# New slot tables for the first three steps of a transformer-layer kernel, one normalized block kept in its own buffer, and the first keys sent by head over two queues

## The chip, the cores and the metric

The kernel runs on one core of a Trainium2 chip. Its time is the device time in microseconds (us) of one execution; the figure given for a kernel is the median of several. The core has five engines that run in parallel, each through its own list of instructions in program order: TensorE (PE, with its weight loads shown as PEld), VectorE (DVE), ScalarE (ACT), GpSimd (POOL) and SyncE (SP), which here only issues DMAs. ACT issues a few DMAs too. The engines wait for each other on semaphores.

## The reference

For 16 sequences of 512 rows with 256 features, the kernel computes one transformer layer: attention with low-rank queries and keys, then a feed-forward part whose weights are rounded to -1, 0 and 1.

```
x = x + attn(layernorm(x))
x = x + ffn(layernorm(x))

attn: c_q = h @ W_DQ + b_DQ;  c_kv = h @ W_DKV + b_DKV          # 256 -> 32
      q = [c_q @ W_UQ + b_UQ, c_q @ W_QR + b_QR]                # 8 heads, 128 + 32
      k = [c_kv @ W_UK + b_UK, h @ W_KR + b_KR]                 # the last 32 shared by all heads
      v = c_kv @ W_UV + b_UV
      softmax(q k^T / sqrt(160)) @ v,  then @ W_O + b_O
ffn:  Wq = clip(round(W / (mean|W| + 1e-5)), -1, 1)
      relu(x @ Wq1.T + b1) @ Wq2.T + b2                         # 256 -> 1024 -> 256
```

## The kernel before, in words

The up-projections of queries and keys are folded into one matrix at the start, so that the scores of a head are a product of a 98-row operand `CQX`/`CQS` (the latent query, as a rounded part and a rest) and a 98-row operand `KS` (the keys of a head, likewise, and two rows for a bias called `g`). The maximum of each score row is found first (product `bMX`, PE, L1126; `reduce_max` into `shift`, DVE, L855), goes as ten more rows into `CQS`, and then the scores are computed once more, turned (product `bST`, PE, L1105), and exponentiated (`E`, ACT, L653). POOL sums the exponentials over the key tiles (`esum`, L569), PE forms the value product (`bU`, L1089) and the sums (`bL`, L1080), DVE divides.

The work on the sequences is a pipeline of steps, s = -2 to 17, one sequence entering per step, and each step has 32 slots, n = 0 to 31. In slot n of step s, PE makes the n-th score product of sequence s and one maximum product of sequence s or s + 1, seven slots ahead. Every other task stands at a slot given by tables: `TASKS_A` for the tasks that prepare a sequence (X0, X1: the normalized rows turned by PE, L1157, and copied by ACT to `xT`, L714; K: latent query and keys, L1162, then ACT L716 to L724 and DVE L931 to L937; G0, G1: the keys of heads 0 to 3 and 4 to 7 into `gst`, L1169, L745, L943; V: the values, L1173; R: the maxima turned and copied into `CQS`, L1177, L733), `TASKS_F` for the feed-forward part (T, H, Y) and the output projection (O0, O1, L1193), `V_AT` for what DVE does, `S_AT` for the normalization on ACT. Steps -1 and 0 have tables of their own (`FIRST_A`, `FIRST_V`, `FIRST_S`), since parts of the pipeline are empty there and one-time work on weights runs beside it. `FIRST_MX[s]` is the slot from which a step makes two maximum products per slot until it has caught up with the seven-slot lead.

Step -2 is the preparation of the weights and of sequence 0, and it ends with the first keys: twelve DMAs from `gst` to `KS`, six issued by SP (L437) and six by ACT (L707), and the two rows of `g`, which go through a buffer in HBM (`gscr`, L474 and L442). Step -1 holds the 32 maxima of sequence 0 and the preparation of sequence 1. Step 0 holds the scores of sequence 0, the maxima of sequence 1, and the eight groups of "turns" of the feed-forward weights (PE L1063, ACT L636), whose rounding is `clip` on DVE (L818 to L825) at the end of step -1. Step 1 has 39 maxima: the 32 of sequence 2 and seven of sequence 3. From step 2 on all steps have the same tables.

In the maxima of sequence 0, four PSUM banks are used in turn; from sequence 1 on, two. The score products use two banks. X, K, G, V and R of all steps share the bank `bGA`, each waiting until the one before it has been read (`ga_free`).

Of the kernel before, what the change touches and what calls it, by code (L numbers as in the profile page):

```python
# [5 lines left out]
F32 = mybir.dt.float32  # L6
# [75 lines left out]
def layer_kernel(nc, x, W_DQ, b_DQ, W_UQ, b_UQ, W_DKV, b_DKV, W_UK, b_UK, W_UV, b_UV, W_QR, b_QR, W_KR, b_KR,  # L82
# [25 lines left out]
    with ctx:  # L108
# [146 lines left out]
        clip_done = sem("clip_done")  # L255
# [55 lines left out]
        SCALE_AT, CLIP_AT, TURN_AT = 20, 28, 4  # L311
        WARM = 3
# [91 lines left out]
        def _(sp):  # L404
# [56 lines left out]
            def step(st):  # L461
                s = st.s
                if st.mx:
                    p = 1 - st.par

                    sp.wait_ge(ga_free, a_index(st, "G1") + 1)
                    key_rows(p, 1)
                    keys(p, 1)
                    sp.dma_start(CQS[p][0:3 * DC, :].bitcast(F32), CQX[p][0:3 * DC, :].bitcast(F32)).then_inc(cqs_in, 16)
                if st.a:  # L470
# [3 lines left out]
                    sp.dma_start(gscr[st.par].rearrange("a h s -> h a s"), grow[DC:DC + H, :, :].bitcast(F32)).then_inc(g_sent, 16)  # L474
# [34 lines left out]
        def _(pool):  # L509
# [73 lines left out]
        def _(act):  # L583
# [54 lines left out]
            def step(st):  # L638
                s = st.s
                if s == -2:  # L640
                    query_weights()
                for n in range(SLOTS):
# [45 lines left out]
            def normalize(s, i):  # L688
# [11 lines left out]
            def first_keys(st, task, p):  # L700
# [549 lines left out]
```

## Time and profile before

| | |
|---|---|
| median of 3 runs | 879.11 us (878.48 to 879.38) |
| the profiled execution, its own time | 879.54 us |
| its span, first to last instruction | 877.7 us |
| PE busy | 839.5 us (96%) |
| DVE, POOL, ACT busy | 708.9, 648.7, 506.4 us (81%, 74%, 58%) |
| granted TensorE clock over the span | 0.973 of full |

Busy time is the share of the span in which an engine has an instruction in work; for PE it says nothing on whether it works at its full pace. The granted clock of a stretch is 1.00 for 2.4 GHz and 0.50 for 1.2 GHz. In a row of the timeline, the first number is the start in us, the second the duration, then engine, line, output and input; a count ("x4") merges neighbours of one kind. A bracket says how long the engine stood idle before the row and what released it.

### The profile page before, as it was taken

To read this page: it belongs to the slowest core of one execution; us is meant where nothing else is said; L and a number is where in the kernel's file an instruction comes from. 1 tells how busy PE (TensorE), PEld (TensorE's weight loads), DVE (VectorE), ACT (ScalarE), POOL (GpSimd) and SP (SyncE) were. 2 spreads that over 40 slices of the span, in tenths; PEclk is the share of its full clock that TensorE was granted. 3 is DMA by queue.
4 is the path that set the end of the run, shared out by engine and by line. 5 is a ranking of instruction groups with operands and counts; after the bars stand their busy time and mean duration, and the time that the engine had idled before them with its cause. 6 is when DMAs were issued, how large, how long until landed. Compare 5 with 4: busy or idle time off the path is not lost.

```text
span 877.7 us, 13891 instructions
## 1 busy us (share of the span) xinstructions
PE 839.5 (96%) x4774; PEld 573.2 (65%) x4774; DVE 708.9 (81%) x1356; ACT 506.4 (58%) x921; POOL 648.7 (74%) x597
## 2 busy tenths in 40 slices
PE   6777998999999999999999999999999999999998
PEld 4444454666777767666777767666677767665667
DVE  4797467979898898979898898979798898875455
ACT  4546546665756565655756565655757556546521
POOL 2006666978887896978887887978887887879962
PEclk9769879999999999999999999999999999999999
DMA  7331312213131313222131413223121313101101
GB/s 228 85 79 31 87 46 64 69 51 83 31 105 47 111 47 85 72 57 80 42 95 42 112 47 91 67 59 86 51 83 38 110 46 86 47 19 31 46 16 37
DMA packets 51063, 59.39 MB, mean 68 GB/s; under 512 B 9553, under 2 KB 36497, under 8 KB 50929
## 3 DMA queue, kind: packets, MB, share of 16 engines
q1 hardware_dynamic: 49456, 57.62, 24.3%
q10 hardware_dynamic: 1536, 0.89, 0.5%
q8 instruction: 38, 0.62, 0.3%
q14 instruction: 33, 0.26, 0.1%
HBM read 21.25 MB, written 8.91 MB: 34 GB/s over the span
## 4 chain that ended last, share of the span: by engine, by line
PE 86%; DVE 7%; ACT 3%; POOL 2%; issue 1%; DMA 1%; SPq 0%; ACTq 0%; POOLq 0%
PE bST L1105 14%; PE bMX L1126 13%; PE bU L1089 13%; PE bL L1080 4%; PE bGA L1162 3%; DVE shift L855 3%; PE bU L1193 3%; PE bGF L1220 3%; PE bL L1206 3%; PE bGF L1193 3%; PE bGF L1217 3%; PE bL L1209 3%; PE bGF L1206 2%; PE bGF L1209 2%; PE bGA L1157 2%; PE bU L1217 2%
## 5 line engine op out<-in xcount | busy, mean ns | idle before, releaser
L653 ACT ACTIVATE E<-bST 128x512 f32<-128x512 f32 x512 | 289.0, 595 | 293.0 <-PE bST L1105 291.4
L855 DVE TENSOR_REDUCE shift<-bMX 128x1 fp32r<-128x512 f32 x496 | 329.8, 682 | 55.8 <-PE bMX L1126 52.2
L569 POOL TENSOR_TENSOR esum<-esum,E 128x512 f32<-128x512 f32 x256 | 321.9, 1288 | 14.3 <-ACT E L653 13.9
L569 POOL TENSOR_TENSOR esum<-E 128x512 f32<-128x512 f32 x128 | 161.7, 1293 | 91.6 <-ACT E L653 91.6
L1105 PE MATMUL bST<-CQS,KS 106*128 106x512 f32 x512 | 219.8, 435 | 3.1 <-ACT E L653 2.3
L1126 PE MATMUL bMX<-KS,CQX 98*128 98x512 f32 x496 | 215.1, 439 | 6.0 <-DVE shift L855 4.7
L1105 PEld LDWEIGHTS bST<-CQS,KS 106*128 106x128 f32 x512 | 97.5, 191 | 79.5 <-issue 42.0
L1126 PEld LDWEIGHTS bMX<-KS,CQX 98*128 98x128 f32 x496 | 96.1, 195 | 41.7 <-DVE shift L855 25.6
L1089 PE MATMUL bU<-E,V 128*32 128x512 f32 x1024 | 119.2, 606 | 0.0
L540 POOL TENSOR_TENSOR vareps<-mv,epsc 128x4 f32<-128x4 f32 x32 | 6.6, 207 | 98.6 <-DVE mv L845 98.6
L1089 PEld LDWEIGHTS bU<-E,V 128*32 128x32 f32 x1024 | 30.3, 111 | 70.6 <-issue 58.9
L1220 PE MATMUL bGF<-w2T,hl 128*128 128x256 f32 x240 | 58.4, 282 | 0.4 <-DVE hl L906 0.4
L1217 PE MATMUL bGF<-w2T,hh 128*128 128x256 f32 x240 | 58.3, 281 | 0.2 <-DVE hh L958 0.2
L573 POOL TENSOR_TENSOR hl<-w1nat,hh 128x512 fp32r<-128x512 f32 x32 | 41.0, 1282 | 10.1 <-ACT hh L759 10.1
L1220 PEld LDWEIGHTS bGF<-w2T,hl 128*128 128x128 f32 x240 | 45.2, 188 | 1.9 <-DVE hl L906 0.6
L1217 PEld LDWEIGHTS bGF<-w2T,hh 128*128 128x128 f32 x240 | 45.3, 189 | 1.6 <-DVE hh L958 0.4
L1206 PE MATMUL bL<-yh,w1T 128*128 128x512 f32 x116 | 45.9, 396 | 0.3 <-ACT w1nat L757 0.2
L1209 PE MATMUL bL<-yl,w1T 128*128 128x512 f32 x116 | 45.9, 395 | 0.0
L943 DVE SCALAR_TENSOR_TENSOR gst<-bGA,bG,gst 128x512 fp32r<-128x512 f32 x31 | 23.1, 747 | 21.1 <-ACT gst L745 21.1
L578 POOL TENSOR_TENSOR x<-x,b2row 128x1024 f32<-128x1024 f32 x16 | 38.2, 2389 | 2.2 <-ACT yln L661 2.2
L661 ACT ACTIVATE yln<-x,nmr,rstd 128x256 f32<-128x256 f32 x64 | 34.7, 591 | 8.7 <-POOL nmr L545 8.3
L553 POOL TENSOR_TENSOR x<-x,battn 128x1024 f32<-128x1024 f32 x16 | 38.4, 2400 | 0.0
(236 smaller groups left out, 1518.2 us busy)
## 6 DMA issues: line engine op xcount, KB each, us to landing
KS<-gst SPq DMA_DIRECT2D x372, 64.0 KB, 2.3
x<-in_L_attn_h_t SPq DMA_DIRECT2D x17, 512.0 KB, 3.9
out<-w1nat SPq DMA_DIRECT2D x64, 128.0 KB, 1.8
xg<-in_L_attn_h_t SPq DMA_DIRECT2D x15, 512.0 KB, 4.1
CQS<-CQX SPq DMA_DIRECT2D x16, 192.0 KB, 2.5
E<-in_L_attn_W_O SPq DMA_DIRECT2D x1, 1024.0 KB
w1nat<-in_L_ffn_W SPq DMA_DIRECT2D x1, 1024.0 KB, 9.6
KS<-gst ACTq DMA_DIRECT2D x12, 64.0 KB, 2.1
```

What stands on the lines that cost most here:

```text
L569: g.tensor_tensor(esum[:, j, :], first, E[:, (q + kt) % NE, j, :], ALU.add).then_inc(es_done, 1)
L573: g.tensor_tensor(hl[:, f, :], hid[:, i, :], hh[:, f, :], ALU.subtract).then_inc(hla_done, 1)
L653: a.activation(E[:, q % NE, j, :], ST[n % 2][:, :], ACT.Exp, scale=SCALE).then_inc(e_done, 1)
L855: v.reduce_max(shift[b % 2][:, m % NT, KM + m // NT:KM + m // NT + 1], mx_bank(b, m)[0][:, :], AX.X).then_inc(mx_done, 1)
L1089: last = mm(U[j * DC:(j + 1) * DC, :], V[p][:, kt, :], E[:, (g * NT + kt) % NE, j, :], start=(kt == 0), stop=(kt == NT - 1))
L1105: mm(ST[n % 2][:, :], KS[st.par][:, gr * G + j, kt * P:(kt + 1) * P], CQS[st.par][:, :], start=True, stop=True).then_inc(st_full, 1)
L1126: mm(bk[:, :], CQX[b % 2][:, t * P:(t + 1) * P], KS[b % 2][0:KM, head, :], start=True, stop=True).then_inc(mx_full, 1)
L1193: last = mm(bk[:, t * D:(t + 1) * D], un[:, gr, q], M[:, gr, :], start=(gr == 0), stop=(gr == NG - 1))
L1206: mm(bk[:, :], w1T[:, k, f], yh[:, k, :], start=(k == 0), stop=False)
L1209: last = mm(bk[:, :], w1T[:, k, f], yl[:, k, :], start=False, stop=(k == KD - 1))
L1217: mm(bk[:, 0:D], hh[:, f, q], w2T[:, f, :], start=(f == tiles[0]), stop=False)
L1220: last = mm(bk[:, 0:D], hl[:, f, q], w2T[:, f, :], start=False, stop=(f == tiles[-1]))
```

## The change

- Steps -1, 0 and 1 get new tables: own slots for PE's and ACT's tasks (`FIRST_A`), for DVE's (`FIRST_V`) and for the normalization (`FIRST_S`); step 1 had the general tables before. `FIRST_MX` is 2, 4, 0 for steps -1, 0, 1, where it was 0, 4, 2.
- In step -2, X1 goes to the score bank `bST1` and no longer waits until X0 has been copied from `bGA`. The copies `RK` and `bkT` of the turned key weights move from ACT to DVE. The statistics of sequence 1 stand on DVE ahead of the key weights.
- The normalized sequence 1 is written over its own input in `x2_0`, where it went to `xg` before.
- The first keys are sent head by head, split otherwise over SP and ACT, and the two rows of `g` of sequence 0 go straight from `xg` to `KS`; `gscr` is written after them.
- PE makes twelve products of 128x32 that nothing reads before the first weights are there, and one more between two groups of turns, where it made three of 128x128.
- The turns of the feed-forward weights start at slot 6 of step 0 (4 before), the scale at slot 18 of step -1 (20), the rounding at slot 24 (28), and the first turns wait for the rounding of `w1` alone.

```diff
-FIRST_A = {-1: {0: "G1", 1: "V", 3: "X0", 5: "X1", 8: "K", 14: "G0", 26: "R"},
-           0: {1: "G1", 6: "V", 9: "X0", 11: "X1", 14: "K", 18: "G0", 29: "R"}}
+FIRST_A = {-1: {0: "G1", 4: "X0", 5: "X1", 8: "V", 9: "K", 20: "G0", 25: "R"},
+           0: {1: "G1", 8: "V", 12: "X0", 14: "X1", 15: "K", 18: "G0", 26: "R"},
+           1: {1: "G1", 6: "V", 8: "X0", 10: "X1", 13: "K", 17: "G0", 26: "R"}}
-FIRST_V = {-1: {"G1": (0, 1), "K": (9, 1), "G0": (15, 0)},
...
+FIRST_V = {-1: {"G1": (1, 0), "K": (10, 0), "G0": (21, 0)},
...
-FIRST_S = {-1: {"ln a": 1, "ln b": 1}, 0: {"ln a": 7, "ln b": 8}}
...
+FIRST_S = {-1: {"ln a": 4, "ln b": 4},
+           0: {"ln a": 8, "ln b": 10},
+           1: {"ln a": 4, "ln b": 5}}
...
-FIRST_MX = {-1: 0, 0: 4, 1: 2}
+FIRST_MX = {-1: 2, 0: 4, 1: 0}
...
-        SCALE_AT, CLIP_AT, TURN_AT = 20, 28, 4
-        WARM = 3
+        SCALE_AT, CLIP_AT, TURN_AT = 18, 24, 6
+        WARM = (12, 1, 0, 0)
...
+        def x_bank(st, task):
+
+            return ST[1] if st.s == -2 and task == "X1" else GA
...
-                for j in range(2):
-                    for k in range(3):
-                        sp.dma_start(KS[0][k * DC:(k + 1) * DC, j, :].bitcast(F32),
-                                     gst[0][j * DC:(j + 1) * DC, k % 2, :].bitcast(F32)).then_inc(k_first[j], 16)
-                    if j == 0:
-                        sp.wait_ge(g_sent, 16)
-                        sp.wait_ge(mask_done[0], 1)
-                        sp.dma_start(KS[0][3 * DC:KM, 0:G, :].bitcast(F32), gscr[0, :, 0:G, :]).then_inc(k_first[0], 16)
+                for j, k in ((0, 1), (1, 0), (1, 1), (1, 2), (3, 0), (3, 1)):
+                    sp.dma_start(KS[0][k * DC:(k + 1) * DC, j, :].bitcast(F32),
+                                 gst[0][j * DC:(j + 1) * DC, k % 2, :].bitcast(F32)).then_inc(k_first[j], 16)
+
+            def first_rows():
+
+                sp.wait_ge(mask_done[0], 1)
+                for a in range(2):
+                    sp.dma_start(KS[0][3 * DC + a:3 * DC + a + 1, 0:G, :].bitcast(F32),
+                                 grow[DC:DC + G, a, :].bitcast(F32)).then_inc(k_first[0], 16)
...
-                if s == -1:
-                    act.wait_ge(g_sent, 16)
                 for t in (2 * i, 2 * i + 1):
-                    last = a.activation(xln[:, t, :], src[:, t, :], ACT.Identity, bias=nmr[:, 0, t:t + 1],
+                    last = a.activation(src[:, t, :], src[:, t, :], ACT.Identity, bias=nmr[:, 0, t:t + 1],
                                         scale=rstd[:, 0, t:t + 1])
...
-                for j in range(2, G):
-                    for k in range(3):
-                        act.dma_start(KS[p][k * DC:(k + 1) * DC, gr * G + j, :].bitcast(F32),
-                                      gst[gr][j * DC:(j + 1) * DC, k % 2, :].bitcast(F32)).then_inc(arrived(j), 16)
+                last_two = [(j, k) for j in range(2, G) for k in range(3)]
+                for j, k in ((0, 0), (0, 2), (2, 0), (2, 1), (2, 2), (3, 2)) if p == gr == 0 else last_two:
+                    act.dma_start(KS[p][k * DC:(k + 1) * DC, gr * G + j, :].bitcast(F32),
+                                  gst[gr][j * DC:(j + 1) * DC, k % 2, :].bitcast(F32)).then_inc(arrived(j), 16)
...
+                v.tensor_copy(RK, tk)
+                v.tensor_copy(bkT, tb[1]).then_inc(rk_done, 1)
...
+                        dve.wait_ge(nm_done[0], 1)
+                        dve.wait_ge(x1_in, 16)
+                        ln_stats(x2[0], 0, 1, range(NT), True)
                         key_weights()
...
+            def keep_busy(times):
+
+                for i in range(times):
+                    mm(GF[:, 0:DC], ident[:, :], ident[:, 0:DC], start=True, stop=True)
+
             def query_weights():
+                pe.wait_ge(cst, 2)
+                keep_busy(WARM[0])
                 pe.wait_ge(cst, 6)
-
-                for i in range(WARM):
-                    mm(GF[:, 0:P], ident[:, :], ident[:, :], start=True, stop=True)
...
-                    pe.wait_ge(clip_done, 4 if i < 4 else 6)
+                    pe.wait_ge(clip_done[i // 4], 2 * (i // 4) + 2)
```

What the tables do to the lists of instructions is shown at three places. First, DVE at the end of step -2 and the start of step -1. `gst1` is the second group of keys of sequence 0 (heads 4 to 7), `shift0` its maxima, `x2_0` sequence 1. Before:

```order
L804 TENSOR_SCALAR nb1<-bGF 128x8
L838 BN_STATS stats<-x2_0 128x6 x4
L843 MEMSET carrier 1x1
L845 BN_AGGR mv<-stats 128x2 x4
L855 TENSOR_REDUCE shift0<-bMX0 128x1
L855 TENSOR_REDUCE shift0<-bMX1 128x1
L943 SCALAR_TENSOR_TENSOR gst1<-bGA,bG,gst1 128x512
L855 TENSOR_REDUCE shift0<-bU 128x1
L855 TENSOR_REDUCE shift0<-bGF 128x1
```

After the change:

```order
L821 TENSOR_SCALAR nb1<-bGF 128x8
L962 SCALAR_TENSOR_TENSOR gst1<-bGA,bG,gst1 128x512
L872 TENSOR_REDUCE shift0<-bMX0 128x1
L872 TENSOR_REDUCE shift0<-bMX1 128x1
L872 TENSOR_REDUCE shift0<-bU 128x1
L872 TENSOR_REDUCE shift0<-bGF 128x1
```

The statistics of sequence 1 are gone from here to an earlier place, and `gst1` now stands ahead of the first maximum.

Second, step 0 around task K. On ACT, `T2`, `CQX0` (twice) and `xg` are the four reads of K's result, `w2T` a turned weight tile, `E` an exponential. Before:

```order
L653 ACTIVATE E<-bST1 128x512
L716 ACTIVATE T2<-bGA,bkc 64x512
L720 ACTIVATE CQX0<-bGA,bkc 32x512
L721 ACTIVATE CQX0<-bGA,bkc 32x512
L724 ACTIVATE xg<-bGA,bkc 8x512
L636 ACTIVATE w2T<-bGF,wsum 128x512
L653 ACTIVATE E<-bST0 128x512
L653 ACTIVATE E<-bST1 128x512
```

After the change:

```order
L670 ACTIVATE E<-bST0 128x512
L731 ACTIVATE T2<-bGA,bkc 64x512
L735 ACTIVATE CQX0<-bGA,bkc 32x512
L736 ACTIVATE CQX0<-bGA,bkc 32x512
L739 ACTIVATE xg<-bGA,bkc 8x512
L670 ACTIVATE E<-bST1 128x512
L655 ACTIVATE w2T<-bGF,wsum 128x512
```

The four reads stand one exponential later, and the next `w2T`, which stood right behind them, has one exponential between. On PE, `bGF<-ident` is one turn of four, `bU<-E,V0` the value product. Before:

```order
L1126 MATMUL bMX1<-KS1,CQX1 128x512
L1063 MATMUL bGF<-ident,yln 128x128
L1063 MATMUL bGF<-ident,x2_1 128x128
L1063 MATMUL bGF<-ident,yln 128x128
L1063 MATMUL bGF<-ident,x2_1 128x128
L1105 MATMUL bST1<-CQS0,KS0 128x512
L1126 MATMUL bMX0<-KS1,CQX1 128x512
L1089 MATMUL bU<-E,V0 32x512 x16
L1105 MATMUL bST0<-CQS0,KS0 128x512
L1169 MATMUL bGA<-T2,A1 128x512
```

After the change:

```order
L1151 MATMUL bMX1<-KS1,CQX1 128x512
L1088 MATMUL bGF<-ident,yln 128x128
L1088 MATMUL bGF<-ident,x2_1 128x128
L1088 MATMUL bGF<-ident,yln 128x128
L1088 MATMUL bGF<-ident,x2_1 128x128
L1130 MATMUL bST1<-CQS0,KS0 128x512
L1151 MATMUL bMX0<-KS1,CQX1 128x512
L1114 MATMUL bU<-E,V0 32x512 x16
L1130 MATMUL bST0<-CQS0,KS0 128x512
L1195 MATMUL bGA<-T2,A1 128x512
L1196 MATMUL bGA<-T2,A2 128x512
L1151 MATMUL bMX1<-KS1,CQX1 128x512
```

The rows look alike, but the group of turns ahead of the product is the sixth of eight where it was the seventh: the one that waits for ACT's `w2T` behind the four reads of K now stands behind the product. K itself is in slot 15, one group of turns and one slot ahead of this piece, where it was in slot 14.

Third, PE at the start of step 1 (the first `CQS1` row). Before:

```order
L1105 MATMUL bST0<-CQS1,KS1 128x512
L1169 MATMUL bGA<-T2,A1 128x512
L1170 MATMUL bGA<-T2,A2 128x512
L1105 MATMUL bST1<-CQS1,KS1 128x512
L1089 MATMUL bU<-E,V0 32x512 x16
L1105 MATMUL bST0<-CQS1,KS1 128x512
L1126 MATMUL bMX0<-KS0,CQX0 128x512
L1126 MATMUL bMX1<-KS0,CQX0 128x512
```

After the change:

```order
L1130 MATMUL bST0<-CQS1,KS1 128x512
L1151 MATMUL bMX0<-KS0,CQX0 128x512
L1151 MATMUL bMX1<-KS0,CQX0 128x512
L1130 MATMUL bST1<-CQS1,KS1 128x512
L1195 MATMUL bGA<-T2,A1 128x512
L1196 MATMUL bGA<-T2,A2 128x512
L1151 MATMUL bMX0<-KS0,CQX0 128x512
L1151 MATMUL bMX1<-KS0,CQX0 128x512
L1114 MATMUL bU<-E,V0 32x512 x16
L1130 MATMUL bST0<-CQS1,KS1 128x512
L1151 MATMUL bMX0<-KS0,CQX0 128x512
```

Four maximum products now stand ahead of the long value product. From step 2 on the lists are the same as before.

## Rows read from the trace of the kernel before

**Rows 1.** Stages: busy us (count) of PE, PEld, DVE, ACT, POOL; granted clock; DMA.

```profile
29.40:57.30 27.90, 20.99 (x58) 13.29 (x58) 25.21 (x41) 12.92 (x22) 0.00 (x0) 0.65 0.38 94
57.30:105.70 48.40, 39.93 (x174) 23.25 (x174) 32.21 (x58) 29.78 (x54) 25.90 (x24) 0.92 0.22 56
105.70:161.00 55.30, 50.94 (x215) 28.07 (x216) 39.88 (x77) 28.99 (x53) 39.19 (x36) 0.85 0.21 57
161.00:210.00 49.00, 49.00 (x289) 34.31 (x288) 43.19 (x84) 30.34 (x57) 40.69 (x38) 1.00 0.27 71
```

**Rows 2.** Timeline of PE, step -2.

```profile
5.57 1.65 PE L983 MATMUL bGF<-ident 128*128 128x128 f32 x6 [5.57 <-POOL wsum L535]
...
12.38 1.11 PE L1157 MATMUL bGA<-ident,xg 128*128 128x128 f32 x4 [0.17 <-ACT xg L695]
14.18 1.12 PE L1157 MATMUL bGA<-ident,xg 128*128 128x128 f32 x4 [0.69 <-ACT xT L714]
...
17.03 3.75 PE L1162 MATMUL bGA<-xT,wk 128*128 128x512 f32 x4 [0.53 <-DVE wk L791]
```

**Rows 3.** Timeline of PE, first maxima products and K in step -1.

```profile
29.41 0.73 PE L1126 MATMUL bMX<-KS,CQX 98*128 98x512 f32 x2 [0.53 <-DMA KS<-gscr]
...
39.67 1.88 PE L1162 MATMUL bGA<-xT,wk 128*128 128x512 f32 x4
```

**Rows 4.** Timeline of ACT and its DMA queue, end of step -2.

```profile
25.24 4.09 ACTq L707 DMA_DIRECT2D KS<-gst  x6
...
30.14 0.69 ACT L745 ACTIVATE gst<-bGA,bG 128x512 fp32r<-128x512 f32 x1
30.71 2.07 ACT L695 ACTIVATE xg<-x,nmr,rstd 128x256 f32<-128x256 f32 x4
```

**Rows 5.** Timeline of DVE, start of step -1.

```profile
29.94 1.29 DVE L855 TENSOR_REDUCE shift<-bMX 128x1 fp32r<-128x512 f32 x2 [2.86 <-PE bMX L1126]
...
33.63 0.69 DVE L855 TENSOR_REDUCE shift<-bU 128x1 fp32r<-128x512 f32 x1 [1.74 <-PE bU L1126]
```

**Rows 6.** The chain that ended last, in order of time, step -1.

```profile
49.33 4.18 DVE shift L855 x7
...
53.78 1.79 DVE shift L855 x3
...
56.70 0.60 ACT CQS L733
```

**Rows 7.** Busy time and granted clock between changes of the clock.

```profile
44.90:61.70 16.80, 13.18 (x31) 8.64 (x32) 16.70 (x28) 5.82 (x12) 0.00 (x0) 0.50 0.32 81
61.70:84.80 23.10, 17.54 (x76) 10.55 (x74) 17.44 (x34) 15.18 (x28) 16.50 (x16) 1.00 0.18 44
...
119.60:130.80 11.20, 11.20 (x28) 7.27 (x28) 7.25 (x13) 3.79 (x8) 6.10 (x5) 0.54 0.01 1
```

**Rows 8.** Timeline of ACT, step 0, the exponential ahead of K's reads.

```profile
81.52 0.60 ACT L653 ACTIVATE E<-bST 128x512 f32<-128x512 f32 x1 [2.10 <-PE bST L1105]
```

**Rows 9.** Timeline of PE, step 0, turns and value product.

```profile
85.78 0.45 PE L1063 MATMUL bGF<-ident,yln 128*128 128x128 f32 x1 [3.31 <-ACT w2T L636]
...
87.65 2.66 PE L1089 MATMUL bU<-E,V 128*32 128x512 f32 x16
89.71 2.32 PE L1089 MATMUL bU<-E,V 128*32 128x512 f32 x20
```

**Rows 10.** Timelines of DVE and of PE, step 1.

```profile
105.74 0.47 PE L1105 MATMUL bST<-CQS,KS 106*128 106x512 f32 x1 [0.82 <-ACT E L653]
...
112.79 2.58 DVE L855 TENSOR_REDUCE shift<-bMX 128x1 fp32r<-128x512 f32 x4 [2.62 <-PE bMX L1126]
...
140.53 0.80 PE L1169 MATMUL bGA<-T,A 128*128 128x512 f32 x1 [2.21 <-DVE xg L937]
```

**Rows 11.** The chain that ended last: task O0 in steps 1 and 2.

```profile
126.75 3.41 PE bU L1193 x8
...
176.59 1.80 PE bU L1193 x8
```

More of the change, by code:

```diff
@@ L254, in layer_kernel @@
         scale_done = sem("scale_done")
-        clip_done = sem("clip_done")
+        clip_done = [sem(f"clip_done{i}") for i in range(2)]
         turn_full = sem("turn_full")
@@ L466, in step @@
                     sp.wait_ge(ga_free, a_index(st, "G1") + 1)
+                    if s == -1:
+                        sp.wait_ge(g_sent, 16)
                     key_rows(p, 1)
@@ L473, in step @@
                     wait(sp, ks_in[1], read)
-                    sp.dma_start(gscr[st.par].rearrange("a h s -> h a s"), grow[DC:DC + H, :, :].bitcast(F32)).then_inc(g_sent, 16)
+                    if s == -2:
+                        first_rows()
+                    if s > -2:
+                        sp.dma_start(gscr[st.par].rearrange("a h s -> h a s"), grow[DC:DC + H, :, :].bitcast(F32)).then_inc(g_sent, 16)
                     if -2 < s < NB - 3:
@@ L485, in step @@
                         first_keys()
+                        sp.dma_start(gscr[0].rearrange("a h s -> h a s"), grow[DC:DC + H, :, :].bitcast(F32)).then_inc(g_sent, 16)
                     else:
@@ L496, in step @@
                     if s == 0:
-                        sp.wait_ge(xln_done, 2)
+                        sp.wait_ge(ga_free, a_index(before(st), "X1") + 1)
                     if s == 1:
@@ L537, in norm @@
             def norm(which, b):
+                if which == 0 and b == 1:
+                    pool.wait_ge(xln_done, 1)
                 pool.wait_ge(mv_done[which], b + 1)
@@ L666, in step @@
                         if n == at + S_LATE.get(task, 0) and st.has_a(task):
+                            if s == -2 and task == "X0":
+                                latent_weights()
                             act_a_task(st, task, a_index(st, task))
                             if s == -2:
-                                if task == "X0":
-                                    latent_weights()
                                 if task == "G0":
@@ L713, in act_a_task @@
                 if task[0] == "X":
-                    a.activation(xT[:, int(task[1]), :], GA[:, :], ACT.Copy).then_inc(ga_free, 1)
+                    a.activation(xT[:, int(task[1]), :], x_bank(st, task)[:, :], ACT.Copy).then_inc(ga_free, 1)
                 elif task == "K":
@@ L817, in clip @@
                 dve.wait_ge(scale_done, 2)
[L818 removed]
+                v.tensor_scalar(w1n, w1n, grec[:, 0:1], -1.0, ALU.mult, ALU.max).then_inc(clip_done[0], 1)
                 for w in w2n:
[L820 to L823 removed]
+                    v.tensor_scalar(w, w, grec[:, 1:2], -1.0, ALU.mult, ALU.max).then_inc(clip_done[1], 1)
+                dve.wait_ge(clip_done[0], 1)
+                v.tensor_scalar(w1n, w1n, 1.0, MAGIC, ALU.min, ALU.add).then_inc(clip_done[0], 1)
+                dve.wait_ge(clip_done[1], 2)
                 for w in w2n:
[L825 removed]
+                    v.tensor_scalar(w, w, 1.0, MAGIC, ALU.min, ALU.add).then_inc(clip_done[1], 1)
             def inner_weights(n):
@@ L881, in dve_task @@
                             output_weights(0)
-                            dve.wait_ge(x1_in, 16)
-                            ln_stats(x2[0], 0, 1, range(NT), True)
                 elif task in ("ln stats a", "ln stats b"):
@@ L994, in query_weights @@
                 last.then_inc(qr_turned, 1)
+                keep_busy(WARM[1])
             def latent_weights():
@@ L1020, in key_weights @@
                 last.then_inc(wg_full, 1)
+                keep_busy(WARM[3])
             def output_weights(part):
@@ L1119, in step @@
                         if b == 0 and head < G and t == 0:
-                            pe.wait_ge(k_first[head], (3 + (head == 0)) * 16)
+                            pe.wait_ge(k_first[head], (3 + 2 * (head == 0)) * 16)
                         elif m % (SLOTS // NG) == 0:
@@ L1148, in pe_a_task @@
             def pe_a_task(st, task, n):
-                if st.s != -2 or task != "G0":
+                if st.s != -2 or task not in ("G0", "X1"):
                     wait(pe, ga_free, n)
@@ L1155, in pe_a_task @@
                     k = int(task[1])
+                    src, to = x2[0] if st.s == -1 else xln, x_bank(st, task)
                     for t in range(NT):
-                        last = tr(GA[:, t * P:(t + 1) * P], xln[:, t, k * P:(k + 1) * P], ident[:, :])
+                        last = tr(to[:, t * P:(t + 1) * P], src[:, t, k * P:(k + 1) * P], ident[:, :])
                 elif task == "K":
```

16 lines of the change are left out of this document (1 added, 15 removed), and 8 rows, old and new, of the table FIRST_V.

## The prediction

> **What bounds the kernel now.** I read the busy time by stage first. From step 2 on, PE is busy in 49.00 of 49.00 us at the full clock [rows 1], and nothing in the change touches that part, so the whole question lies in the first 161 us. There PE is not the bound all the time: steps 0 and 1 take 48.40 and 55.30 us with PE busy in 39.93 and 50.94, at mean clocks of 0.92 and 0.85 [rows 1]. Step 1 has less to do than step 2 (no Y tasks) and takes 6.3 us longer. Step -1 takes 27.90 us, of which DVE is busy 25.21 [rows 1]: DVE bounds it. I then read the clock between its changes, and last the timelines and the chain of waits at the tasks that the new tables move.
>
> **Step -2 (to the first maxima product, 29.41).** X1 started 1.80 us after X0 because it waited for ACT's copy [rows 2]; straight behind it, it starts 0.9 later (four transposes in 1.11). Against that, X0 may start some 0.3 later, since DVE now makes the key copies as well, before those PE needs. I take 0.6 earlier for K. The direct rows of `g` and the split by head remove the wait for the DMA from `gscr`, but PE stood idle only 0.53 us for it, behind its own products [rows 3]. The first maxima product then starts 0.6 + 0.5 = 1.1 us earlier, at 28.3. The statistics moved on DVE lie ahead of the key weights, in an idle stretch, if the input of sequence 1 has landed by then; I cost them at nothing, and up to 1 us if not. The twelve fillers load a 128-wide weight twice each; six such loads took 1.65 us [rows 2], so 24 take at most 6.6, or about 5.4 if the loads alone count, and they start about 1.6: they end about 7 to 8, near the start of the first turn, at a cost of 0 to 0.6; I take 0.
>
> **Step -1 (to the first score product, behind ACT's `CQS` at 56.70).** DVE now takes `gst1` ahead of the first maximum. ACT must deliver its half, and ACT is held by six DMA issues of 4.09 us, then two copies, then `gst` at 30.14 [rows 4]. With K's 0.6 us all this ends 0.6 earlier: `gst1` on DVE runs 30.3 to 31.05, and the first maximum is read at 31.05, 1.1 us later than the 29.94 of before. DVE then lost 1.74 us of idle time right behind `gst1` [rows 5]; that is gone, because four products stand ready. What comes late next is X0 in slot 4: ACT's four normalizations (2.07 us, [rows 4]) end at 32.3, four transposes follow at the low clock, and m4 reaches DVE at 33.8, 0.4 us after m3 is read. X1 costs 0.5 more in the same way. In slot 9, K (1.88 us at the full clock, [rows 3]) stands before m14 with four banks as cover, 2.4 us of maxima: 0.9 lost. Sum: 31.05, 32 maxima at 0.60 (4.18 for seven, [rows 6]) = 19.2, three reads of K 2.3, `gst0` 0.7, the scales 0.25, the three waits 1.8: 55.3, against 55.57 before. So step -1 gives back nearly all of the front's gain. Then a new wait: `gst0` of sequence 1 was done by 49.3, where the next row starts [rows 6]; in slot 21 it is done at 52.9, and ACT's six issues behind it (4.1 us, [rows 4]) hold the queue to 57.1. `CQS` for slot 25 is queued behind them: it starts at 57.1 where it was 56.70, and the first score product waits for it. Net: +0.4 us. Bounds: -1.5 (no waits at K and X, and no queue) to +2.5 (K at the low clock: 3.75 instead of 1.88, [rows 2, 3]).
>
> **Step 0 (48.40 us).** (a) PE stood 3.31 us before the seventh turns for `w2T`, which was behind the four reads of K on ACT [rows 9]. In the new order the group before the product is the sixth, released by ACT before K, and the seventh stands behind the value product, which covers ACT's 2.8 us of reads. All 3.3 us go. (b) During that idle stretch the clock fell; the first half of the value product took 2.66 us for 16 [rows 9], where the second half ran 20 in 2.32. I take 1.2 us for it. (c) In slots 4 to 15, PE, ACT and DVE hold each other: PE busy 17.54, ACT 15.18, DVE 17.44 of 23.10 us [rows 7]. The normalization is now in slots 8 and 10 and X0 in 12, so that a slot never holds two long ACT tasks; the lockstep of two maxima per slot at 1.2 us gives 81.9 for the start of the product by my working, against 87.65: 1.5 us beyond (a) and (b), with ACT's wait of 2.10 [rows 8] as the place. R three slots earlier saves another 0.6 at the end. Ideal: 3.3 + 1.2 + 1.5 + 0.6 = 6.6. Every place where I let two engines run without friction is in (c); I take half of it and of R: 5.5. Bounds: 2 (the wait of (a) partly returns at K) to 8 (PE's and ACT's waits all gone). POOL's sums start later, behind the later normalization, but their use in slot 19 is covered by the value product.
>
> **Step 1 (55.30 us).** Two maxima per slot now start in slot 0 and not in slot 2, so DVE's idle 2.62 us before 112.79 [rows 10] is used while PE is in the value product, and the catching up ends in slot 7, not 11: task O0 stood 21.0 us behind the step's first score product (126.75 less 105.74, [rows 10, 11]), and comes to 18.0 by the count of DVE's 14 maxima and five other reads. That is 3.0. O0 itself ran at the low clock, 3.41 us against 1.80 one step later [rows 11], in a stretch granted 0.54 [rows 7]: 1.6 if the clock holds. K one slot further ahead of G0 takes 0.5 of the wait of 2.21 [rows 10]. Sum 5.1; as the clock is about an even bet here (PE still waits for DVE in slots 2 to 6), I take 4.5. Bounds: 1.5 to 7.5.
>
> **The sum.** 0.4 - 5.5 - 4.5 = -9.6. The profiled execution took 879.54 us, 1.84 more than its span, and 0.43 more than the median of 879.11. So 879.5 - 9.6 = 869.9 by its own time, 869.5 on the median's scale. All bounds together reach from 862 (-1.5, -8, -7.5) to 878 (+2.5, -2, -1.5).
>
> **A rule weighed.** K in step -2 took 3.75 us and the same four products 1.88 in step -1 [rows 2, 3], so PE was at 1.2 GHz until about 21 although it had been at work since 5.57; the column of the granted clock does not show this. The Trainium skill (TensorE: Matmul & The Clock Gate, Part 1: The HAM clock gate) says that the half rate is the idle default and that sustained activity releases it. By that rule fillers from 1.6 us on would have PE fast before X0. The trace speaks against it here: three fillers and the small products between 5.57 and X0 at 12.38 did not bring the full clock by K at 17.03, and the new fillers are of the same small kind.
>
> **The rivals.**
> 1. *The fillers wake the clock before X0.* X0, X1 and the small products save about 1.3 us, K 1.9 (3.75 less 1.88, [rows 2, 3]), all on the path to the first keys: 3.2 more. 866.5. For it: PE starts four us earlier. Against: see above. Chance 0.12.
> 2. *The stall only moves.* In step 0, ACT carries 15.18 us in 23.1 [rows 7] in uneven pieces; K's reads begin no earlier, since the exponential of slot 16 is now ahead of them, and step 1 falls to the low clock again. Then step 0 gives 2.5 and step 1 1.5: 875.5. Chance 0.17.
> 3. *Slower: the low clock lasts through step 0.* It was low from 44.9 to 61.7 though PE was busy 13.18 of 16.80 us, and rose where the first turns began [rows 7]. These begin two slots later now. If it stays low up to the product, the 17.54 us of full-clock work in the 23.10 become 35.1, 12 more; with the 9.6 gained that is +2.4: 881.9. It decides once more than about 15 us of that work is slow, since 5.6 us of idle time cover the rest. Against: two maxima per slot still start in slot 4. Chance 0.05.
> 4. *Nothing comes of it:* gains in step 0 and losses in step -1 cancel within 0.2%. Chance 0.04.
>
> My forecast has 0.62. A measurement of this kernel can tell about 0.2% (1.8 us) from no change. Faster: 0.62 + 0.12 + 0.17 less a little for the second rival's tail, 0.89; same 0.05; slower 0.06. The range, 863 to 877.5, takes in the first two rivals and leaves out the third.
>
> **What would show it.** Right: the first maxima product near 28.3 and DVE's first read near 31; the first score product at 57 to 59; no wait for `w2T` before the turns ahead of the value product, and this product starting near 82 and at 1.00 of the clock; the first score product of step 1 near 100, that of step 2 near 151; 49.0 us per step behind it. Wrong: K of step -2 in 1.9 us (rival 1), ACT waiting for score products for 2 us and more around slot 16 (rival 2), a granted clock of 0.50 between 62 and 82 (rival 3), or a step 2 longer than 49.0 us, which none of this allows for.

## The result and the profile after

The median went from 879.25 us (4 runs, 878.48 to 879.92) to 866.04 us (4 runs, 865.81 to 868.75): ratio 0.9857, 95% interval 0.9836 to 0.9878, 13.2 us less. The profiled execution took 866.2 us and its span is 864.4 us, against 879.54 and 877.7. The forecast was 869.5 us, its range 863 to 877.5.

The stages of the changed kernel, cut at the first maxima product, the first score products of steps 0, 1 and 2, and one general step; busy us (count) of PE, PEld, DVE, ACT, POOL, then granted clock, DMA share and GB/s:

```profile
29.40:57.30 27.90, 18.55 (x57) 11.31 (x55) 25.90 (x42) 11.99 (x20) 0.00 (x0) 0.79 0.35 86
57.30:98.20 40.90, 38.18 (x174) 22.80 (x174) 31.91 (x59) 29.48 (x53) 25.45 (x24) 0.93 0.26 65
98.20:147.30 49.10, 44.45 (x215) 24.86 (x216) 38.63 (x74) 28.72 (x53) 39.32 (x36) 0.97 0.25 67
147.30:196.30 49.00, 49.00 (x288) 34.06 (x287) 43.41 (x85) 30.17 (x57) 40.68 (x38) 1.00 0.26 71
```

Against [rows 1]: the first score product of step 0 stands where it stood, step 0 takes 40.9 us for 48.4, step 1 takes 49.1 for 55.3, and a general step 49.0 as before. So step 0 gave 7.5 and step 1 gave 6.2; the 13.7 are 13.3 at the end of the span.

The preparation and the start of step -1. Timeline of PE, changed kernel (start, duration, then in brackets the idle time before and its releaser):

```profile
1.52 5.33 PE L1001 MATMUL bGF<-ident 128*128 128x32 f32 x24 [1.52 <-POOL ident L535]
7.71 1.88 PE L1010 MATMUL bST<-ident,E 32*128 32x32 f32 x16 [0.86 <-DMA E<-in_L_attn_b_UK]
...
16.07 3.75 PE L1188 MATMUL bGA<-xT,wk 128*128 128x512 f32 x4 [0.52 <-DVE wk L808]
...
28.55 0.63 PE L1151 MATMUL bMX<-KS,CQX 98*128 98x512 f32 x2
```

K comes 0.96 us earlier than in [rows 2], and at 3.75 us it is at 1.2 GHz as before. The first maxima product comes 0.86 earlier than in [rows 3]. DVE and ACT with its DMA queue, same kernel:

```profile
29.93 0.75 DVE L962 SCALAR_TENSOR_TENSOR gst<-bGA,bG,gst 128x512 fp32r<-128x512 f32 x1 [5.53 <-ACT gst L760]
30.60 1.28 DVE L872 TENSOR_REDUCE shift<-bMX 128x1 fp32r<-128x512 f32 x2
...
52.52 4.01 ACTq L722 DMA_DIRECT2D KS<-gst  x6
...
56.63 0.59 ACT L748 ACTIVATE CQS<-bGA 10x512 fp32r<-10x512 f32 x1 [5.24 <-issue]
```

DVE reads its first maximum at 30.60, 0.66 later than in [rows 5], since `gst1` is ahead of it. At the end of the step `CQS` starts at 56.63, 0.1 us after ACT's six issues end; in [rows 6] it started at 56.70.

Step 0 up to the value product. One row for the stretch from the first score product to this product, the kernel before and then the changed one:

```profile
57.34:87.65 30.31, 23.77 (x91) 15.11 (x91) 24.13 (x44) 19.66 (x36) 16.50 (x16) 0.89 0.15 35
```

```profile
57.28:81.18 23.90, 22.53 (x87) 14.28 (x88) 20.36 (x39) 16.35 (x31) 13.89 (x15) 0.89 0.19 46
```

PE stood idle for 6.54 us of it (30.31 less 23.77) and now for 1.37. Of the 6.4 us gained, 5.2 are idle time and 1.2 are work, in the main the one group of turns that now comes behind the product. PE's timeline where the 3.31 us of [rows 9] were, and the two places of step 1 that [rows 10, 11] showed:

```profile
80.18 0.27 PE L1088 MATMUL bGF<-ident,yln 128*128 128x128 f32 x1
...
81.18 3.64 PE L1114 MATMUL bU<-E,V 128*32 128x512 f32 x32
...
115.31 1.89 PE L1219 MATMUL bU<-M,un 128*128 128x256 f32 x8
...
126.39 0.50 PE L1130 MATMUL bST<-CQS,KS 106*128 106x512 f32 x1 [1.76 <-ACT E L670]
```

The turns ahead of the product wait for nothing, and the product runs at the full clock. O0 takes 1.89 us. In this view it took 3.62 us in the kernel before (the chain of [rows 11] counts 3.41 of it):

```profile
126.55 3.62 PE L1193 MATMUL bU<-M,un 128*128 128x256 f32 x8
```

### The profile page after: what moved, and what is told of

Read it like the earlier page. It is cut to its first block, busy times and chain, and to the rows that moved or that the text cites. A ratio compares the mean times of both kernels' runs of the same rounds, so it can differ in the third digit from the quotient of the medians.

```text
span 864.4 us, 13934 instructions
## 1 busy us (share of the span) xinstructions
PE 835.2 (97%) x4794; PEld 573.8 (66%) x4794; DVE 708.8 (82%) x1358; ACT 505.4 (58%) x919; POOL 648.5 (75%) x597
## 4 chain that ended last, share of the span: by engine, by line
PE 87%; DVE 6%; POOL 2%; ACT 2%; issue 1%; ACTq 1%; DMA 1%; SPq 0%; POOLq 0%
PE bST L1130 14%; PE bMX L1151 14%; PE bU L1114 13%; PE bL L1105 4%; PE bGA L1188 3%; PE bGF L1246 3%; PE bL L1232 3%; PE bGF L1219 3%; PE bGF L1243 3%; PE bL L1235 3%; PE bU L1219 3%; DVE shift L872 3%; PE bGF L1232 2%; PE bGF L1235 2%; PE bGA L1183 2%; PE bU L1243 2%
## 5 line engine op out<-in xcount | busy, mean ns | idle before, releaser
L1151 PEld LDWEIGHTS bMX<-KS,CQX 98*128 98x128 f32 x496 | 95.2, 192 | 42.1 <-DVE shift L872 28.3
```

The costliest lines, as they stand in the source:

```text
L1151: mm(bk[:, :], CQX[b % 2][:, t * P:(t + 1) * P], KS[b % 2][0:KM, head, :], start=True, stop=True).then_inc(mx_full, 1)
```

## The experiments

Each has a theory and a rival on record. All are the changed kernel with one thing undone or altered, but for two that are the kernel before with one thing added. P0 is the start of the value product in slot 17 of step 0 and P3 that of the one in slot 1 of step 2: 87.65 and 163.45 us in the trace of before, 81.18 and 149.92 in that of after. The length of a step is counted from its first score product to that of the next step.

**1. Step 1 as before** (`e1_step1_old`)

```diff
-           1: {1: "G1", 6: "V", 8: "X0", 10: "X1", 13: "K", 17: "G0", 26: "R"}}
...
-FIRST_MX = {-1: 2, 0: 4, 1: 0}
+FIRST_MX = {-1: 2, 0: 4, 1: 2}
```

> The changed kernel with step 1 on the tables of before (general slots, two maxima per slot only from slot 2). Theory, that step 1's own table earned the 6.1 us by which the step is shorter (55.3 to 49.2): the time comes to 872.1 (866.0 + 6.1), step 1 lasts about 55, O0 stands 21 us behind the step's first score product and the granted clock falls to 0.50 for some 10 us in it. Rival, that step 1 is shorter only because step 0 hands over earlier and in better order: 866 to 868, step 1 stays at 49 to 51 us.

869.63 us (868.74 to 871.37), ratio 0.9895 (0.9867 to 0.9923): 3.6 us above the changed kernel, between theory and rival. Step 1 takes 53.8 us, where it is 55.3 in before and 49.1 in after. P0, which this edit does not touch, was 1.3 us early in this execution.

**2. Step 0 as before** (`e2_step0_old`)

```diff
-           0: {1: "G1", 8: "V", 12: "X0", 14: "X1", 15: "K", 18: "G0", 26: "R"},
+           0: {1: "G1", 6: "V", 9: "X0", 11: "X1", 14: "K", 18: "G0", 29: "R"},
...
-        SCALE_AT, CLIP_AT, TURN_AT = 18, 24, 6
+        SCALE_AT, CLIP_AT, TURN_AT = 18, 24, 4
```

> The changed kernel with step 0 on the tables of before and the turns from slot 4 again. Theory, that step 0's table earned 7.6 us (48.4 to 40.8): 873.6, with PE idle 3 us and more ahead of the turns before the value product. Rival, that a part of it came from what stands ahead (the rounding earlier, its two semaphores apart): 869 to 872, and the stage is 43 to 46 us long.

874.13 us (871.87 to 876.57), ratio 0.9945 (0.9929 to 0.996): 8.1 us above the changed kernel. The theory stands: step 0 takes 48.4 us again (58.70 to 107.09). PE's timeline shows the stall back in its place and at its size:

```profile
87.15 0.45 PE L1088 MATMUL bGF<-ident,yln 128*128 128x128 f32 x1 [3.32 <-ACT w2T L655]
...
89.02 3.49 PE L1114 MATMUL bU<-E,V 128*32 128x512 f32 x24
```

**3. The kernel before with K one slot and the turns two slots later** (`e9_before_k15`): three numbers that take the 3.31 us away.

```diff
-           0: {1: "G1", 6: "V", 9: "X0", 11: "X1", 14: "K", 18: "G0", 29: "R"}}
+           0: {1: "G1", 6: "V", 9: "X0", 11: "X1", 15: "K", 18: "G0", 29: "R"}}
...
-           0: {"G1": (1, 1), "ln stats a": (4, 0), "ln stats b": (4, 1), "K": (15, 1), "G0": (19, 0), "LT0": (21, 0), "rec0": (22, 0),
+           0: {"G1": (1, 1), "ln stats a": (4, 0), "ln stats b": (4, 1), "K": (16, 1), "G0": (19, 0), "LT0": (21, 0), "rec0": (22, 0),
...
-        SCALE_AT, CLIP_AT, TURN_AT = 20, 28, 4
+        SCALE_AT, CLIP_AT, TURN_AT = 20, 28, 6
```

> The kernel before with three numbers changed: K of step 0 in slot 15 (14), its DVE reads in slot 16 (15), the turns from slot 6 (4). Theory, that the wait of 3.31 us for w2T and the low clock behind it are one fault of order: both go, 4.5 us, 874.7; the value product starts near 84 at the full clock. Rival, that the wait moves into the slots behind (ACT is the bound there): 877 to 879, with an idle time of 2 us and more on PE between 78 and 90.

873.0 us (872.07 to 873.9), ratio 0.9931 (0.9904 to 0.9958): 6.2 us from three numbers. P0 is 3.24 us earlier, the stall and no more. At the start of step 1, 2.1 us of that are left; at P3 the gain is 6.18. So 4.1 us came in step 1, which this kernel leaves alone: its mean clock was 0.97 and not 0.85, and O0 ran in 1.89 us at the full clock (start 122.04).

**4. The kernel before with the new step 1 alone** (`f4_before_step1_new`)

```diff
-FIRST_MX = {-1: 0, 0: 4, 1: 2}
+FIRST_MX = {-1: 0, 0: 4, 1: 0}
...
+           1: {1: "G1", 6: "V", 8: "X0", 10: "X1", 13: "K", 17: "G0", 26: "R"}}
```

> The kernel before with the new tables of step 1 alone (its slots for PE, ACT and DVE, the normalization, and FIRST_MX 0 for step 1). Theory (step 1 has a gain of its own): the step's tables save 3.0 to 3.6 us by the earlier catching up, and more if O0 then runs at the full clock: 875.0. Rival (the gain of step 1 is one of step 0): what step 1 gained in the changed kernel came from entering it at the full clock; then with step 0 as before, O0 is still cold at 3.4 us and the time is 878, at most 1 us lower than before.

874.0 us (872.67 to 875.65), ratio 0.9944 (0.9929 to 0.996): 5.5 us, so the tables of step 1 have a gain of their own, larger than expected. Step 1 of experiment 1, of experiment 3 and of this one, in rows like those of the stages above:

```profile
96.89:150.72 53.83, 48.30 (x216) 26.43 (x216) 39.72 (x77) 29.04 (x53) 39.40 (x36) 0.90 0.23 61
```

```profile
103.67:154.85 51.18, 45.67 (x215) 24.87 (x216) 39.69 (x77) 28.75 (x53) 37.17 (x34) 0.97 0.23 60
```

```profile
104.42:154.61 50.19, 45.72 (x215) 25.84 (x216) 38.68 (x74) 28.61 (x53) 38.97 (x36) 0.93 0.24 63
```

Set them beside before ([rows 1], 55.3 us at 0.85) and after (49.1 us at 0.97). Old tables at a mean clock of 0.85, 0.90 and 0.97: 55.3, 53.8 and 51.2 us, so the clock is worth 4.1. Old and new tables at 0.97: 51.2 and 49.1, so the order is worth 2.1. Each of these lengths is from one execution. Idle time is not what the clock changed: PE stood idle for 4.4 us in before and for 5.5 in experiment 3.

O0 tells the same. It started 20.8 us behind the step's first score product in before (126.55), 18.4 in experiment 3 with the same tables at the higher clock, and 17.1 in after. PE's wait at G0 is 2.19 to 2.21 us with the old tables (before, experiments 1 and 3). With the new ones it is gone, and a wait for `E` of 1.75 and 1.76 us stands nearby (here and in after).

**5. Step -1 as before** (`e3_stepm1_old`)

```diff
-FIRST_A = {-1: {0: "G1", 4: "X0", 5: "X1", 8: "V", 9: "K", 20: "G0", 25: "R"},
+FIRST_A = {-1: {0: "G1", 1: "V", 3: "X0", 5: "X1", 8: "K", 14: "G0", 26: "R"},
...
-        SCALE_AT, CLIP_AT, TURN_AT = 18, 24, 6
+        SCALE_AT, CLIP_AT, TURN_AT = 20, 28, 6
```

> The changed kernel with step -1 on the tables of before (and scale and rounding at slots 20 and 28). Theory, that step -1's new table gave the front's gain back (X0, X1 and K wait, ACT's six issues of keys stand ahead of CQS): step 0 starts about 1 us earlier than 57.28, near 56.3, and the time is 865.0. Rival, that the new table saved what it cost: step 0 starts at 58 to 59, time 867 to 868, since V ahead of the maxima costs DVE its 1.7 us again.

866.15 us (862.45 to 867.2), ratio 0.9841 (0.9802 to 0.988). The first score product came at 56.79, and the new tables of step -1 are worth nothing that can be measured.

**6. G0 of step -1 in slot 15** (`f1_g0_early`)

```diff
-FIRST_A = {-1: {0: "G1", 4: "X0", 5: "X1", 8: "V", 9: "K", 20: "G0", 25: "R"},
+FIRST_A = {-1: {0: "G1", 4: "X0", 5: "X1", 8: "V", 9: "K", 15: "G0", 25: "R"},
...
-FIRST_V = {-1: {"G1": (1, 0), "K": (10, 0), "G0": (21, 0)},
+FIRST_V = {-1: {"G1": (1, 0), "K": (10, 0), "G0": (16, 0)},
```

> The changed kernel with task G0 of step -1 in slot 15 (its read on DVE in (16, 0)) instead of slots 20 and 21; nothing else. In the changed kernel the six DMA issues of ACT behind G0 took 4.01 us from 52.52 and CQS, which waits behind them, started at 56.63 while R was there at 55.02; the first score product stood idle 1.69 us for it. Theory (queue): with G0 done near 49.5 the issues end near 53.7, CQS starts near 55.1, the first score product moves from 57.3 to about 55.8, and the time is some 1.0 to 1.5 us lower, about 864.8. Rival (clock): the first score product is earlier, but the stretch behind it runs at the low clock for as much longer, and the value product of step 0 stays near 81.2: 866. Rival (other wait): G0 between the maxima delays R on PE and DVE, and CQS does not move.

866.85 us (864.98 to 867.13), ratio 0.9855 (0.9839 to 0.987): the rival that nothing is left of it. ACT and its queue:

```profile
47.99 3.75 ACTq L722 DMA_DIRECT2D KS<-gst  x6
54.73 0.59 ACT L748 ACTIVATE CQS<-bGA 10x512 fp32r<-10x512 f32 x1 [8.77 <-PE bGA L1203]
```

`CQS` now follows R (PE, 53.74) and not the queue; from R to the first score product it is 1.63 us where it was 2.26 in after (55.02 to 57.28). So the queue held the path for 0.6 us, or for some 1.0 if one allows for R, which took 0.56 us in after and 0.95 here. The first score product is at 55.37. That is not a gain of this edit: K of step -2 ran at the full clock in this execution, and the unedited kernel with the same front ("after again" below) had that product at 54.33. No gain is left at the end.

**7. The first keys as before** (`e7_keys_old`)

```diff
-                for j, k in ((0, 1), (1, 0), (1, 1), (1, 2), (3, 0), (3, 1)):
-                    sp.dma_start(KS[0][k * DC:(k + 1) * DC, j, :].bitcast(F32),
+                for j in range(2):
+                    for k in range(3):
+                        sp.dma_start(KS[0][k * DC:(k + 1) * DC, j, :].bitcast(F32),
...
+                        sp.dma_start(KS[0][3 * DC:KM, 0:G, :].bitcast(F32), gscr[0, :, 0:G, :]).then_inc(k_first[0], 16)
```

> The changed kernel with the first keys as before: SP sends heads 0 and 1, ACT heads 2 and 3, the rows of g go through the buffer in HBM. Theory: the first maxima product is late by about 0.3 to 0.5 us (landing at 28.4 against 28.2), but DVE takes gst1 first and is not ready for it before 30.6, so nothing is lost: 866.0. Rival, that the order by head carries the start of step -1: later by 1 us and more, 867.

866.55 us (864.65 to 869.97), ratio 0.9875 (0.9848 to 0.9901), first maxima product at 28.55. Order and route of the first keys have no measurable worth: in after DVE is not ready for a maximum before 30.60.

**8. ACT's six key DMAs of step -1 on SP** (`e6_keys_on_sp`)

```diff
-                        keys(st.par, 0, s > -1)
+                        keys(st.par, 0)
...
-                                if task == "G0":
-                                    first_keys(st, task, 1)
+                                pass
```

> The changed kernel with ACT's six DMAs of the second sequence's keys in step -1 issued by SP. Theory, that CQS waited 1.7 us behind them: step 0 starts near 55.7 instead of 57.28, and 1.0 to 1.6 us of it last, 864.4 to 865.0. Rival, that DVE's rounding (busy to about 60) sets the start of the maxima of step 0 anyway, or that the keys, now all on one queue, come late for them: step 0 is longer by what it starts earlier, 866.0.

870.7 us (869.82 to 871.21), ratio 0.9916 (0.9901 to 0.9931): slower than the changed kernel by 4.7. SP's queue, PE, and then busy time and clock of three stretches:

```profile
51.92 7.49 SPq L464 DMA_DIRECT2D KS<-gst  x12
59.51 1.21 SPq L468 DMA_DIRECT2D KS<-gscr  x2
...
61.47 0.74 PE L1150 MATMUL bMX<-KS,CQX 98*128 98x512 f32 x2 [1.20 <-DMA KS<-gscr]
...
65.00:70.00 5.00, 5.00 (x18) 4.13 (x18) 3.99 (x12) 2.58 (x5) 2.35 (x5) 0.50 0.50 116
70.00:75.00 5.00, 5.00 (x16) 3.57 (x15) 3.42 (x6) 3.14 (x7) 5.00 (x5) 0.50 0.04 15
```

The first score product came 1.2 us earlier (56.06). But twelve issues in a row take SP 7.49 us, the rows of `g` are issued behind them, and PE waits 1.20 us for them at 61.47. Then the clock was at 1.2 GHz until past 75, where it is at 2.4 GHz from 64 on in after, and P0 came at 84.75, 3.6 late. In kind this is the third rival of the prediction: PE alone fills the stretch once it is slow. That the wait brought the clock down fits this trace but isn't shown by it alone: the unedited kernel was at the low clock in much of 62 to 69 us in its second execution (below), without such a wait.

**9 to 12. The fillers** (`e4_nofill`, `e5_widefill`, `f2_wide_g0_early`) **and the changed kernel itself once more** (`f3_after_again`)

```diff
-        WARM = (12, 1, 0, 0)
+        WARM = (0, 0, 0, 0)
```

```diff
-                    mm(GF[:, 0:DC], ident[:, :], ident[:, 0:DC], start=True, stop=True)
+                    mm(GF[:, :].rearrange("p (a b) -> p a b", a=4), ident[:, :],
+                       ident[:, None, :].broadcast_to([P, 4, P]), start=True, stop=True)
...
-        WARM = (12, 1, 0, 0)
+        WARM = (3, 0, 0, 0)
```

The first diff is that of `e4_nofill`, the second that of `e5_widefill`; `f2_wide_g0_early` has the second together with experiment 6.

> The changed kernel without any of the thirteen filler products. Theory, that the small fillers do not lift the clock (K of step -2 still takes 3.75 us in the changed kernel): 866.0, within 0.5 us, K of step -2 at 16.0 and 3.75 us long. Rival, that they keep the clock up between 24 and 31 us, where it fell before and did not fall after: the products of the output weights take longer, the first maxima product starts 0.5 us later, and the time is 866.5 to 868.

> The changed kernel with three filler products of 512 columns in place of the twelve of 32, in about the same time (1.6 to 7). Theory that the width counts and a wide filler wakes the clock: K of step -2 takes 1.9 us instead of 3.75 and X0, X1 half, the first maxima product comes 2.5 to 3 us earlier, 863.0 to 863.8. Rival, that the clock falls back before X0, since only small products run from 7.7 to 12: K at 3.75, 866.0.

> Both edits that may beat the changed kernel: three fillers of 512 columns at the front (which by themselves brought the preparation forward by 4 us and the time to 864.6) and G0 of step -1 in slot 15. Theory: the two add up, since the one is in step -2 and the other at the end of step -1: 863.3, first score product near 52. Rival: what is gained ahead of step 0 is lost in step 0 to the low clock, as 1.6 us of the 3.9 were with the wide fillers alone: 864.5, no better than with the wide fillers alone.

> The changed kernel itself once more, unedited, on the same chip as the others of this group, to set them against: 866.0, and its profiled execution shows how far the starts of the first score product (57.3), of step 0's value product (81.2) and of step 1's second one (149.9 for the first in step 2) move between two executions of one program. Both theories of the step 0 gain want the value product between 80 and 82.5.

| | median, us | ratio to before, 95% | K of step -2 | first maxima product | P3 |
|---|---|---|---|---|---|
| after | 866.04 | 0.9857 (0.9836 to 0.9878) | 3.75 | 28.55 | 149.92 |
| after again | 866.24 | 0.9856 (0.9838 to 0.9874) | 1.96 | 25.48 | 148.63 |
| no fillers | 865.89 | 0.9861 (0.984 to 0.9881) | 3.75 | 28.48 | 149.70 |
| three wide | 864.62 | 0.9851 (0.9834 to 0.9868) | 1.96 | 24.56 | 147.77 |
| three wide, G0 early | 864.74 | 0.9842 (0.9824 to 0.9861) | 3.75 | 27.39 | 148.38 |

PE's timeline of the run again, of no fillers, of three wide, and of three wide with G0 early:

```profile
15.65 1.96 PE L1188 MATMUL bGA<-xT,wk 128*128 128x512 f32 x4 [0.52 <-DVE wk L808]
```

```profile
7.60 1.88 PE L1010 MATMUL bST<-ident,E 32*128 32x32 f32 x16 [7.60 <-DMA E<-in_L_attn_b_UK]
```

```profile
1.53 5.25 PE L1001 MATMUL bGF<-ident 128*128 128x512 f32 x6 [1.53 <-POOL ident L535]
7.66 1.15 PE L1011 MATMUL bST<-ident,E 32*128 32x32 f32 x16 [0.88 <-DMA E<-in_L_attn_b_UK]
...
14.74 1.96 PE L1189 MATMUL bGA<-xT,wk 128*128 128x512 f32 x4 [0.52 <-DVE wk L808]
```

```profile
7.60 1.15 PE L1011 MATMUL bST<-ident,E 32*128 32x32 f32 x16 [0.58 <-DMA E<-in_L_attn_b_UK]
...
14.88 3.75 PE L1189 MATMUL bGA<-xT,wk 128*128 128x512 f32 x4 [0.52 <-DVE wk L808]
```

Three things follow. First, the sixteen transposes that start at 7.6 to 7.7 take 1.88 us with the narrow fillers and with none, and 1.15 behind the wide ones, both times: there the narrow fillers change nothing, and the wide ones have PE faster. Second, what comes behind that differs between executions: with the narrow fillers K took 1.96 us in two of eight traces (after again and experiment 6), 3.38 or 3.67 in three and 3.75 in three, and with the wide ones 1.96 in one and 3.75 in the other. One profile doesn't tell what the fillers do to K.

Third, of the 3.1 us that the second execution was ahead at the first maxima product, 2.95 were left at the first score product (54.33 for 57.28), 1.4 at P0 and 1.3 at P3. Step -1 passed the gain on, and step 0 lost half of it. The same ten microseconds of step 0, from 5.7 us behind its first score product, in after again and then in after:

```profile
60.00:70.00 10.00, 9.45 (x29) 6.64 (x29) 8.24 (x20) 5.50 (x11) 5.66 (x8) 0.66 0.40 96
```

```profile
63.00:73.00 10.00, 8.69 (x38) 5.21 (x38) 9.51 (x22) 6.82 (x15) 5.71 (x8) 1.00 0.39 92
```

At 0.66 of the clock PE made 29 products in the time in which it made 38 at 1.00.

The wide fillers give 1.4 and 1.5 us on the medians of two kernels. Set against the runs of the kernel before made beside them, it is 0.5 and 1.2 us by the ratios, with overlapping intervals; a gain is possible, not shown. G0 adds nothing.

## Why the prediction was right, and where it was off

The sign and the places held; the time came out 3.5 us below the forecast of 869.5. Two terms of the sum were too small, the lockstep in step 0 and the clock in step 1, and one was much too large, the order in step 1 (the value product in step 0 was too large by 0.5). That the two terms of step 1 erred in opposite ways is luck, and it brought the total nearer.

- **Front and step -1** (+0.4 forecast, -0.06 measured). The first maxima product at 28.55 (28.3 forecast), DVE's first read at 30.60 (31.05), the first score product at 57.28 (57.7). The gain of the front is given back by step -1, as worked out: the step went from 27.9 to 28.7 us. Of the three waits of DVE, those at X0 and X1 came (0.47 and 0.51 us, for 0.4 and 0.5), and the one at K hardly (0.15, for 0.9). That `CQS` is behind ACT's six issues was right, at 0.6 to 1.0 us (experiment 6). Experiments 5 and 7 find nothing to measure in the tables of step -1 and in the first keys. The other edits of step -2 (the bank of X1, the copies and the statistics on DVE) were not tried by themselves.
- **Step 0** (-5.5 forecast, -7.5 measured). Term (a), 3.3 us, is right: the wait is gone, it comes back at 3.32 with the old order (experiment 2) and by itself it is 3.24 (experiment 3). Term (b) was 1.2 for the value product and is 0.7: 4.37 us for all 32 in before, 3.64 now. Term (c), the lockstep, was 1.5, and half of that in the sum; it is 3.1, the 6.4 us ahead of the product less (a): 1.9 of idle time (5.2 less 3.3), the rest work that moved behind the product or ran at a low clock. Experiment 3, which takes out (a) alone, leaves the same remainder (27.1 us from the first score product to P0, 23.9 in after). The halving was the mistake: the working by slots gave 81.9 for the product's start, it started at 81.18, and the loss of friction that the discount stood for did not come. Behind the product 1.1 us were gained (18.1 from product to the next step, now 17.0): (b) and some 0.4 for R and the rest, where 0.6 had been worked out for R.
- **Step 1** (-4.5 forecast, -6.2 measured). The split failed. The order was 3.0 and 0.5, and the runs show 2.1 at equal clock (experiment 4); the clock was 1.6, from O0 alone, and they show 4.1. The 3.0 came from O0's start, 21.0 us behind the first score product and 18.0 afterwards. But some 2.4 us of the 21.0 were low clock and not order, since O0 stood at 18.4 with the old tables at a clock of 0.97 (experiment 3). It is 17.1 in after. The 0.5 at K has its place: a wait of 2.2 us gave way to one of 1.76. For the clock, [rows 7] had the number to bound it: 11.2 us at 0.54 are 5.2 us of lost work (11.2 times 0.46), of which O0 is only a part.
- **The parts are not independent.** Step 1 is worth 5.5 us alone (experiment 4) and 3.6 on top of the rest (experiment 1). The three numbers of experiment 3 are worth 2.1 in step 0 and 4.1 in step 1. Each of them by itself had O0 at the full clock in its trace, and that gain is there once. With old tables in step 1 O0 took 3.62, 2.98 and 1.89 us in three traces; with the new ones 1.89 us in ten traces of eleven and 2.71 in the other. Which wait brings the clock down ahead of O0 was not settled.

The first rival (fillers wake the clock) had the time nearest to the result (866.5; its own terms give 866.3), but not its reason: without fillers the time is the same. Where the clock did come early in step -2, it took 3.1 us off the front (3.2 worked out) and 1.3 off the end. The rule weighed there (the Trainium skill, TensorE: Matmul & The Clock Gate, Part 1: The HAM clock gate: idle means half rate, sustained activity releases it) holds for the wide fillers, with 1.15 us for 1.88 in both traces, though K behind them was at the low clock in one. The same section of the Trainium skill says that the moment of the rise differs between runs of one kernel, by half a microsecond either way in its example; the trace agrees in kind, with 1.96 and 3.75 us for K in two executions of one program. In size it does not: the four products ahead of K, at 14.5 us, took 0.61 us in one and 1.02 in the other, and K ended at 19.8 in the slow one, so the two moments are over 4 us apart. The doubt in the prediction, that fillers of a small kind do nothing, held for the transposes behind them and for the median; for K it is open. The second rival (the stall only moves) falls: PE waited 1.37 us in all ahead of the product, and ACT waited at most 1.02 us for a score product between 75 and 85 us. So does the third: the clock was 1.00 from 65 us to the product (its time, 881.9, is on the scale of the profiled execution; on that of the median it is 881.5).

## What to carry to other kernels

A wait that ends last in a lockstep of engines can have a small cause, one long group of instructions in the queue of the engine that is waited for: here three numbers in the tables give 6.2 us by themselves, and the whole change 13.2. Where a stall goes, price the low clock over the whole stretch that the profile shows at it, not over the one instruction that was looked at, and count that gain once. Take it out before the order is priced: a distance read in a stretch at the low clock holds both. A gain at the front of a pipeline is not yet one at the end; here 2.95 of 3.1 us came through the next step and 1.3 through the one behind it, which ran longer at the low clock.

## What the runs showed of the hardware

- Six DMA issues held ACT's queue for 3.75 to 4.09 us in the rows shown and twelve held SP's for 7.49, 0.62 to 0.68 us each; what stood behind them waited.
- The column of the granted clock read 1.00 between 10 and 20 us in after, while K took 3.75 us for what it did in 1.96 us in another execution; in the run of three wide with G0 early it read 0.50 between 15 and 20 us for the same 3.75 us. In after the column shows no change before 30 us, and up to there the durations tell the clock and not the column.
- PE looks busy in a stretch at 1.2 GHz: in experiment 8 it is busy in 5.00 of 5.00 us at 0.50 of the clock, in after in 3.97 of 4.00 us at 1.00 over 76 to 80 us. Step 1 had PE 92% busy where it took 55.3 us at 0.85 (before), and 89% busy where it took 51.2 us at 0.97 with the same tables (experiment 3).
